# A square moved ahead of two high-part splits on ScalarE, and two low-part splits moved ahead of a mask on VectorE

**Trace summary.** One profiled execution on the slowest core, in us unless ns is written; L12 is line 12 of the kernel. 1 busy time (PEld: TensorE's weight loads), 2 busy tenths in 40 slices (PEclk: granted clock), 3 DMA queues, 4 the chain that ended last, 5 costly groups with the idle time before them and its releaser, 6 DMA issues.

```text
span 455.0 us, 7324 instructions
## 1 busy us (share of the span) xinstructions
PE 447.3 (98%) x2184; PEld 377.3 (83%) x2184; DVE 298.6 (66%) x697; ACT 239.0 (53%) x451; POOL 256.1 (56%) x213
## 2 busy tenths in 40 slices
PE   8999999999999999999999999999999999999994
PEld 7888888888888888888888888888888888888994
DVE  3756757576675766758577575766748577575874
ACT  4745446465563735645465454654556455463643
POOL 2684557655474563746547464673647735574542
PEclk9999999999999999999999999999999999999998
DMA  7920103304041131411213121131402304020022
GB/s 242 409 111 1 48 1 121 112 1 138 0 169 65 45 95 46 138 46 48 91 46 138 46 95 43 47 137 46 134 4 92 115 23 138 1 71 24 0 94 93
DMA packets 11251, 37.72 MB, mean 83 GB/s; under 512 B 1248, under 2 KB 1760, under 8 KB 11232
## 3 DMA queue, kind: packets, MB, share of 16 engines
q1 hardware_dynamic: 11088, 37.36, 23.9%
q10 hardware_dynamic: 144, 0.13, 0.1%
HBM read 29.10 MB, written 8.39 MB: 82 GB/s over the span
## 4 chain that ended last, share of the span: by engine, by line
PE 98%; DMA 1%; DVE 0%; issue 0%; POOLq 0%; POOL 0%; ACT 0%
PE ring L302 49%; PE zt L302 39%; PE fin L302 10%; DMA wqk_sb<-wqk 1%; POOLq L86 0%; POOL rstd L694 0%; ACT xo L670 0%; DVE xo L871 0%; DVE stats L881 0%; DVE meanvar L887 0%; DVE var_eps L891 0%; DVE shift L903 0%
## 5 line engine op out<-in xcount | busy, mean ns | idle before, releaser
L702 POOL TENSOR_TENSOR sqsum<-sqsum,sq 128x512 f32<-128x512 f32 x112 | 145.5, 1299 | 164.9 <-ACT sq L574 164.6
L520 ACT ACTIVATE rel_hi<-ring 128x512 fp32r<-128x512 f32 x128 | 76.6, 598 | 191.1 <-DVE ring L808 191.0
L784 DVE TENSOR_TENSOR rel_lo<-ring,rel_hi 128x512 fp32r<-128x512 f32 x128 | 88.4, 691 | 103.1 <-ACT sq L574 94.6
L808 DVE TENSOR_TENSOR ring<-ring,adj_sb 128x512 f32<-128x512 f32 x128 | 88.6, 692 | 32.2 <-PE ring L302 29.9
L302 PE MATMUL zt<-rel_hi,xn_hi 128*128 128x512 f32 (+1 forms) x272 | 103.2, 379 | 0.0
L302 PE MATMUL zt<-rel_hi,xn_lo 128*128 128x512 f32 (+1 forms) x272 | 102.5, 377 | 0.0
L302 PE MATMUL zt<-rel_lo,xn_hi 128*128 128x512 f32 (+1 forms) x272 | 102.5, 377 | 0.0
L302 PE MATMUL ring<-y_hi,xt_hi 128*128 128x512 f32 x256 | 100.0, 391 | 0.0
L302 PE MATMUL ring<-y_lo,xt_hi 128*128 128x512 f32 x256 | 99.9, 390 | 0.0
L302 PE MATMUL ring<-y_hi,xt_lo 128*128 128x512 f32 x256 | 99.6, 389 | 0.0
L574 ACT ACTIVATE sq<-ring 128x512 f32<-128x512 f32 x112 | 66.6, 595 | 0.0
(11 more groups left out here) (56 smaller groups left out, 472.1 us busy)
## 6 DMA issues: line engine op xcount, KB each, us to landing
xo<-x SPq DMA_DIRECT2D x16, 512.0 KB, 3.4
out<-xo SPq DMA_DIRECT2D x15, 512.0 KB, 2.6
raw<-xT SPq DMA_DIRECT2D x14, 512.0 KB, 4.0
raw<-x SPq DMA_DIRECT2D x14, 512.0 KB, 3.5
adj_sb<-adj SPq DMA_DIRECT2D x8, 512.0 KB, 8.7
raw<-xT SPq DMA_DIRECT2D x4, 256.0 KB, 5.0
wqk_sb<-wqk SPq DMA_DIRECT2D x2, 256.0 KB, 2.7
out<-xo SPq DMA_DIRECT2D x3, 128.0 KB, 1.9
```

The lines of the kernel that those rows point to most:

```text
L520: return nc.scalar.activation(dst, src, ACT.Copy)
L702: nc.gpsimd.tensor_tensor(sqsum[h][:, :], sqsum[h][:, :], sq[(ADDS * h + j - 1) % 2][:, :], ALU.add).then_inc(added, 1)
L784: return nc.vector.tensor_tensor(dst, src, hi.bitcast(F32), ALU.subtract)
L808: nc.vector.tensor_tensor(t, t, adj_sb[:, j, (k % 2) * HALF:(k % 2 + 1) * HALF], ALU.mult).then_inc(masked, 1)
```

**Timings so far.**

| | before |
|---|---|
| time, median of 3 runs | 456.08 us (455.92 to 456.74) |
| profiled execution: its own time | 457.21 us |
| profiled execution: span | 455.0 us |
| PE (TensorE matmul) busy | 447.3 us, 98% |
| PEld (weight load) busy | 377.3 us, 83% |
| DVE (VectorE) busy | 298.6 us, 66% |
| POOL (GpSimd) busy | 256.1 us, 56% |
| ACT (ScalarE) busy | 239.0 us, 53% |
| chain that ended last | PE 98%, DMA 1% |
| granted TensorE clock | 0.996 of full |

**Computes.**

```python
def gnn(x, adj, Wq, Wk, Wv):              # x: 8 x 1024 x 256, adj: 1024 x 1024, all f32
    q = einsum('bnd,ed->bne', x, Wq)
    k = einsum('bnd,ed->bne', x, Wk)
    v = einsum('bnd,ed->bne', x, Wv)
    rel = einsum('bnd,bmd->bnm', q, k)
    rel = adj.T[None, :, :] * rel
    rel = rel / norm(rel, axis=2, keepdims=True)
    return einsum('bnm,bmd->bnd', rel, v)

out = layernorm(x + gnn(x, adj, Wq, Wk, Wv), axis=-1)   # eps 1e-5
```

**Patch.** In each steady unit ScalarE now squares tile 1 directly after it has taken its high part, and only then takes both high parts of zt. VectorE takes both low parts of zt in a row, ahead of the mask of tile 2, where the second came behind it. The first and the last unit keep their order. No instruction, size or wait is added or taken away.

```diff
@@ ScalarE, def unit(u, k)
                 split_tile(u, k, 0)
                 if not odd:
                     split_xn(u, k, 1)
-                split_rel(u, k, 1)
+                split_tile(u, k, 1)
                 split_zt(u - 1, 0)
-                square(u, k, 1)
                 split_zt(u - 1, 1)
                 (split_xt if odd else split_xn)(u, k, 2)
                 split_tile(u, k, 2)
@@ VectorE, def unit(u, k)
                 fold_sums(p, 0)
                 rel_split(u, k, 1)
                 zt_split(p, 0)
+                zt_split(p, 1)
                 mask(u, k, 2)
-                zt_split(p, 1)
                 move_sums(p, 1)
                 rel_split(u, k, 2)
                 fold_sums(p, 1)
```

**Outcome.** The edit hardly moved the run time (-0.28%).

| | before | after |
|---|---|---|
| time, median of 11 runs each | 456.89 us (455.92 to 457.05) | 455.70 us (454.93 to 455.94) |
| ratio, 95% interval | | 0.9972 (0.9964 to 0.9980) |
| profiled execution: own time / span | 457.21 / 455.0 us | 455.94 / 453.7 us |
| TensorE busy | 447.3 us | 445.7 us |
| granted TensorE clock | 0.996 | 0.997 |

The kernel became 0.28% faster by the ratio, which is about 1.3 us; the interval leaves out 1. The two medians are 1.2 us apart. The median of before stands 0.8 us above the one of three runs shown ahead of the prediction, since more runs of it were made.

A forecast was written before the change was run, and what follows sets the result against it. The prediction took TensorE, busy for 98% of the span, to bound the kernel. Saving 0.05 to 0.12 us in each of 14 units, 0.7 to 1.7 us in all, gave 455.0 us, range 454.0 to 456.2.

The forecast's parts named there:

- That the low part is what the load waits for: At relation tile 0's first product, TensorE's weight load waits for zt's second low part; 13 such pauses sum to 3.1 us.
- The new order and its times: Second zt low part ends near 205.4 instead of 206.48; mask of tile 2 slips from 205.20 to about 205.3, costing nothing.
- The price of one pause: At the first product into zt, 0.05 to 0.12 us saved per unit, in 14 units: 0.7 to 1.7 us.
- The forecast's way to a slower kernel: Square's buffer wait and late mask delay splits; TensorE pauses 0.1 us per unit, 457.4 us; slower by over 0.2%: chance 0.07.

**Why the prediction was right, and where it was rough.**

**Main cause.** TensorE, busy for 98% of the span, was held up once in each of 14 steady units (in 13 of them by a pause that the profile shows), at the first product that overwrites the zt banks (the ones that hold the product of the masked scores with x), because VectorE's second low part of the previous unit's zt ended just when the weight load was due. The change ends that low part 1.07 us ahead of the load, and the pauses (3.1 us of idle time before the loads) are gone. A unit takes 27.40 us in place of 27.51 us, 1.47 us over 13 units, and the kernel 455.70 us in place of 456.89 us (ratio 0.9972, interval 0.9964 to 0.9980). With the two low parts put in a row on VectorE alone, or the square put ahead on ScalarE alone, the low part also came in time, and the gain was the same.

**That the low part is what the load waits for: right.** The profile called the pause "issue", TensorE's own. The prediction read it as the wait for the low part, from 0.11 us between the end of one and the start of the other. With that low part alone put one small copy later it started 0.32 us later, the pause in a unit grew from 0.17 to 0.50 us, the unit from 27.51 to 27.83 us, and the kernel to 461.49 us (ratio 1.010).

**The new order and its times: right.** The prediction put the second low part's end near 205.4; counted in the same frame (the unit ran 0.40 us earlier) it was 205.40. It had the mask of tile 2 slip by 0.1 us at no cost; it slipped by 0.11 us. With only VectorE's order changed it slipped by 0.60 us and still cost nothing (455.41 us).

**What each half is worth: not seen.** The prediction summed the change as one. VectorE's order alone gave a ratio of 0.9972, ScalarE's alone 0.9971, both together 0.9972. In the kernel before, the load followed the end of the low part by 0.07 to 0.32 us; either half puts the low part 0.48 us or more ahead of it.

**The price of one pause: right in sum, wrong in its make-up.** The prediction took 0.05 to 0.12 us for each of 14 units, from one odd unit's lateness and the mean pause. The mean was 0.11 us, but odd units lost 0.03 to 0.05 us, three even ones 0.12 to 0.13 us, three others 0.23 to 0.24 us and the last, unit 14, 0.02 us. That the mean fell inside the range was in part luck, as the unit that was read shows neither of the larger prices, and the prediction named no cause for them. They went with the order of TensorE's own list: in even units two waits on parts of xn, long done, stood behind the wait for the low part. With those two put ahead of it, and nothing else, every load came 0.11 or 0.12 us behind the low part, a unit took 27.43 us, and the kernel 456.23 us (ratio 0.9983, interval 0.9974 to 0.9992). So more than half of what the change saved could be had by that order too. What exactly TensorE spends there stays open: in unit 14, which stands outside the loop and waits for constants, the same two waits behind the same one cost nothing (its load came 0.07 us behind the low part). The late low part is the cause of all of it, since without it there is no pause at all; the waits behind it set the size in the six even units of the loop.

**The forecast time.** 1.1 us of gain were forecast and about 1.3 us measured. 455.0 us against 455.7 us is a difference of the base: the three runs first shown had a median 0.8 us lower than the eleven made in all.

**The forecast's way to a slower kernel** (a square waiting for its buffer, a mask too late) did not come: the square follows the high part of tile 1 without idle time, and no new pause shows on TensorE. Its sum was a little off too: 14 pauses of 0.1 us on 456.08 us make 457.5 us and not 457.4.

**What to carry to other kernels.**

When one engine is busy for 98% of the span, look at its few pauses one by one, over all kinds of unit, and measure for each how long before it the last operand was finished; a pause named "issue" can still be a wait for another engine. Once the operand comes in time, more slack is worth nothing, so two reorderings that each supply it do not add. Put the waits that are sure to be satisfied ahead of the one that blocks: here two of them left behind it cost 0.1 to 0.2 us in each even unit of a loop, though nothing in the one even unit outside it.

**What the runs showed of the hardware.**

- A weight load followed the end of the VectorE instruction it needed by 0.11 or 0.12 us when that wait was last in TensorE's list. With two satisfied waits behind it, it was 0.21 to 0.32 us in six units inside a loop and 0.07 us in the one outside it.
- A weight load that came 0.12 us later than its usual place cost TensorE only about 0.02 to 0.05 us. The Trainium skill, page "TensorE: Matmul & The Clock Gate", section "Step-by-step: what each phase is for", says that TensorE pulls weight loads ahead of matmuls in flight. The trace agrees, with loads 0.22 us ahead of their matmul in the kernel after; this lead shrank to 0.10 us at such a load, and to 0.03 us at loads that came 0.2 us late or more. With the lead used up a further delay passed on one to one (0.32 us on VectorE, 0.31 to 0.32 us per unit).
- A copy that VectorE is busy with for 0.17 us, put ahead of a low part, made that low part start 0.32 us later.
